# A Mamba block with a gated feed-forward: constant products ahead of the first transposes, dt projected from its high parts first, the last tile gated in halves on VectorE, and new instruction orders on four engines

### What does this kernel compute?

```
xn = layernorm(x)
# Mamba part
z, xBC, dt = split(xn @ W_in.T, [512, 1280])          # W_in: 1312 x 256
xs, B, C = split(silu(causal_conv(xBC, 4 taps) + bias), [512, 640])
dt = clip(softplus(dt + dt_bias), 0.001, 0.1)
dA_cs = cumsum(dt * -exp(A_log)) inside each chunk
y = (C B^T * exp(segment sums) * dt) xs  +  exp(dA_cs) * C @ previous_states  +  xs * D
y = y * silu(z)
y = y * rsqrt(mean(y * y) + eps) * norm_w
attn = y @ W_out.T                                     # W_out: 256 x 512
# feed-forward, weights through float8_e4m3
ffn = ((silu((xn @ gate) * gs) * ((xn @ up) * us)) @ down) * ds
out = x + attn + ffn
```

### What was edited?

Six things change. (1) TensorE multiplies constants, 18 times before the first transpose and 5 times before the first projection, into a bank used only later. (2) dt's projection is the first, and for the first half it waits for xn_hi only, then for xn_lo ahead of its last two matmuls. (3) The quarters of the squares are added in pairs as before, but each such addition waits for the sum of the tile before. (4) The last tile is added and gated on VectorE in two halves (`gate_last`) instead of once on VectorE and once on GpSimd; the output projection's first half waits for the first half. (5) The order of jobs is new on TensorE, ScalarE, VectorE and GpSimd. (6) The sharing of banks is new.

The core of the diff, with the orders at the start and the end of the lists:

```diff
 BANKS = [
-    [("xn_0", 0), ("dt", 0), ("conv_0", 0), ("gu", 2), ("conv_5", 1), ("dtok", 1), ("z_1", 1), ("xtok", 3),
...
+    [("xn_0", 0), ("dt", 0), ("conv_5", 0), ("xn_1", 1), ("conv_4", 1), ("down", 0), ("seg", 3), ("gu", 12),
...
+    [("z_0", 0), ("z_1", 0), ("z_2", 0), ("btcb", 1), ("gu", 1), ("gu", 5), ("s", 1), ("xtok", 1), ("gu", 10),
...
+    [("xn_0", 1), ("gu", 0), ("gu", 4), ("conv_1", 1), ("seg", 1), ("y", 0), ("inter", 1), ("gu", 15), ("z_2", 1),
...
-                "y": lambda: (skip_added, n + 1),
+                "y": lambda: (skip_added, n + 1 + (n == NN - 1)),
...
             def sum_quarters(n):
                 pool.wait_ge(square_ready, n + 1)
+                if n:
+                    pool.wait_ge(sqsum_ready, n)
...
# GpSimd's list
             add_magic(0, 0)
+            take_magic(0, 0)
+            add_magic(0, 1)
+            take_magic(0, 1)
+            add_magic(0, 2)
+            take_magic(0, 2)
+            add_magic(1, 0)
             reciprocal_std(1)
-            add_magic(0, 1)
             scaled_mean()
...
-            gated(7)
             reciprocal_rms(6)
+            reciprocal_rms(7)
             add_ffn(6)
             add_ffn(7)
-            reciprocal_rms(7)
...
+            def warm_up(count, to):
+                for _ in range(count):
+                    pe.matmul(to[:, 0:2 * P], tri[:, :], whole[:, :, :], start=True, stop=True)
...
-                if (k, t) == (0, 0):
-                    pe.wait_ge(const_in, 16)
...
                 pe.wait_ge(w_lo_ready, parts_in * KT)
-                pe.wait_ge(xn_lo_ready, (b + 1) * KT)
+                if (name, b) == ("dt", 0):
+                    pe.wait_ge(xn_hi_ready, KT)
+                else:
+                    pe.wait_ge(xn_lo_ready, (b + 1) * KT)
                 ops = [(w, a, k) for w, a in ((w_hi, xn_hi), (w_lo, xn_hi), (w_hi, xn_lo)) for k in range(KT)]
                 for n, (w, a, k) in enumerate(ops):
+                    if (name, b, n) == ("dt", 0, 2 * KT):
+                        pe.wait_ge(xn_lo_ready, KT)
...
-                    pe.wait_ge(y_ready, n + 1)
+                    pe.wait_ge(*(y_ready, n + 1) if n < NN - 1 else (last_half, 1))
+                elif n == NN - 1:
+                    pe.wait_ge(y_ready, NN)
...
# TensorE's list
+            pe.wait_ge(const_in, 16)
+            warm_up(18, bank[7])
             for i in range(4):
                 turn_xn(0, 0, i)
             for i in range(4):
                 turn_xn(0, 1, i)
-            convolved(0, 0)
+            warm_up(5, bank[7])
             dt_projection(0)
-            convolved(1, 0)
-            convolved(2, 0)
-            turn_xn(1, 0, 0)
-            convolved(3, 0)
...
+            for i in range(4):
+                convolved(i, 0)
             gates(0, 0)
-            turn_xn(1, 0, 3)
             convolved(4, 0)
...
             convolved(5, 0)
             gates(1, 0)
+            turn_xn(1, 0, 0)
+            turn_xn(1, 0, 1)
+            gates(2, 0)
+            turn_xn(1, 0, 2)
+            turn_xn(1, 0, 3)
+            gates(3, 0)
...
+            within_chunks(7, 3)
+            turn_inter(7)
             out_projection(6, 0)
             out_projection(6, 1)
-            within_chunks(7, 3)
             down(21)
-            turn_inter(7)
             sum_of_squares(6)
             down(22)
+            sum_of_last_squares()
             down(23)
             out_projection(7, 0)
-            sum_of_last_squares()
             out_projection(7, 1)
...
+            def gate_last(half):
+
+                n = NN - 1
+                src = wait_filled(dve, "y", n)
+                if half == 0:
+                    dve.wait_ge(skip_ready, n + 1)
+                    dve.wait_ge(sz_ready, NM * NB)
+                    dve.wait_ge(y_ready, n)
+                ms = slice(half * NM // 2, (half + 1) * NM // 2)
+                at = skipped[:, n % 2, ms, :].rearrange("p m l -> p (m l)")
+                dve.tensor_tensor(at, src[:, half * 2 * P:(half + 1) * 2 * P], at, ALU.add).then_inc(skip_added, 1)
+                dve.wait_ge(skip_added, n + 1 + half)
+                dve.tensor_tensor(sz[:, NB - 1, ms, S - P:S], skipped[:, n % 2, ms, :], sz[:, NB - 1, ms, S - P:S],
+                                  ALU.mult).then_inc(last_half if half == 0 else y_ready, 1)
...
# VectorE's list
-            weights_low("bcdt", 0)
...
             variance_eps(0)
+            weights_low("bcdt", 0)
             weights_low("bcdt", 1)
...
             xn_low(0, 0)
             token_stats(1, 0)
+            xn_low(0, 1)
             exponent_bits(0)
-            xn_low(0, 1)
-            token_stats(1, 1)
...
-            add_skip(7)
+            gate_last(0)
+            gate_last(1)
             mean_square(6)
+            result(6)
+            mean_square(7)
             ffn_result(6)
             ffn_result(7)
-            result(6)
-            mean_square(7)
             result(7)
```

More of the change, by code:

```diff
@@ L30 @@
 BANKS = [
[3 rows of a table removed]
[L34 to L40, removed]
@@ new lines @@
+    [("conv_1", 0), ("dtok", 0), ("conv_5", 1), ("conv_2", 1), ("conv_3", 1), ("dtok", 1), ("csT", 1), ("btcb", 3),
+     ("seg", 9), ("seg", 10), ("down", 2), ("xtok", 7), ("seg", 29)],
+    [("z_0", 0), ("z_1", 0), ("z_2", 0), ("btcb", 1), ("gu", 1), ("gu", 5), ("s", 1), ("xtok", 1), ("gu", 10),
+     ("gu", 13), ("btcb", 2), ("inter", 0), ("seg", 6), ("s", 5), ("seg", 13), ("btcb", 4), ("s", 9), ("seg", 16),
+     ("gu", 18), ("gu", 21), ("out", 2), ("y", 4), ("s", 13), ("seg", 28), ("seg", 30), ("y", 6), ("y", 7),
+     ("squares", 7)],
@@ L469, in _ @@
             add_magic(1, 2)
             take_magic(1, 1)
-            add_magic(2, 0)
             take_magic(1, 2)
-            add_magic(2, 1)
+            clear_xdiag()
+            for i in range(3):
+                add_magic(2, i)
+            fuse_low(0)
             take_magic(2, 0)
-            add_magic(2, 2)
             take_magic(2, 1)
+            fuse_low(1)
+            fuse_low(2)
+            cs_low(0)
+            decayed_x(0)
             take_magic(2, 2)
-            fuse_low(0)
@@ L479, in _ @@
-            clear_xdiag()
-            for i in range(1, 4):
+            d_times_x(0)
+            d_times_x(1)
+            fuse_low(3)
+            decayed_state(1)
+            for i in range(4, 7):
                 fuse_low(i)
[L482 to L485, removed]
+            decayed_state(2)
+            fuse_low(7)
+            decayed_x(1)
+            for i in range(8, 12):
                 fuse_low(i)
-            decayed_x(0)
@@ L488, in _ @@
[L488 to L492, removed]
-            cs_low(1)
[L494 to L499, removed]
+            decayed_x(2)
+            decayed_state(3)
+            gated(0)
+            decayed_state(4)
+            cs_low(1)
+            sum_quarters(0)
+            sum_halves(0)
@@ L500, in _ @@
             d_times_x(2)
             fuse_low(12)
[L502 to L505, removed]
             decayed_state(5)
+            gated(1)
             decayed_state(6)
-            decayed_x(4)
[L509 to L516, removed]
+            fuse_low(13)
@@ L527, in _ @@
[L527 to L530, removed]
+            d_times_x(4)
+            reciprocal_rms(0)
+            sum_halves(1)
+            add_ffn(0)
+            gated(3)
+            d_times_x(5)
+            decayed_state(10)
+            fuse_low(18)
+            sum_quarters(2)
+            fuse_low(19)
+            fuse_low(20)
+            reciprocal_rms(1)
+            sum_halves(2)
+            add_ffn(1)
+            sum_quarters(3)
@@ L802, in _ @@
-            for i in range(1, 4):
-                turn_xn(1, 1, i)
             convolved(5, 0)
             gates(1, 0)
+            turn_xn(1, 0, 0)
[4 more added lines that the diff above has]
+            gates(3, 0)
+            turn_xn(1, 1, 0)
+            turn_xn(1, 1, 1)
             tokens_of_b(0)
-            gates(2, 0)
+            turn_xn(1, 1, 2)
             tokens_of_b(1)
             gate_up(0)
+            turn_xn(1, 1, 3)
@@ L810, in _ @@
+            gate_up(1)
+            turn_dt(0)
+            gate_up(2)
             convolved(0, 1)
-            gate_up(1)
+            convolved(1, 1)
+            cumulative_da(0)
+            gate_up(3)
             dt_projection(1)
-            gate_up(2)
-            cumulative_da(0)
+            gate_up(4)
+            turn_tokens(0)
+            gate_up(5)
+            sums_of_da(0)
+            gate_up(6)
+            convolved(2, 1)
+            gate_up(7)
+            convolved(3, 1)
@@ new lines, in _ @@
+            tokens_of_b(2)
+            turn_dt(1)
+            turn_tokens(2)
+            from_states(0)
+            chunk_states(1)
+            turn_inter(0)
+            segments(1, 2)
+            cumulative_da(1)
+            sums_of_da(1)
+            from_states(1)
+            segments(1, 3)
+            tokens_of_b(3)
```

(284 more changed lines are left out.)

559 lines of the change are left out of this document (202 added, 357 removed), and 2 rows, old and new, of the table BANKS.

### What does the profiler show before the change?

One profiled execution on the slowest core, in us unless ns is written; L12 is line 12 of the kernel. 1 busy time (PEld: TensorE's weight loads), 2 busy tenths in 40 slices (PEclk: granted clock), 3 DMA queues, 4 the chain that ended last, 5 costly groups with the idle time before them and its releaser, 6 DMA issues.

```text
span 167.6 us, 3951 instructions
## 1 busy us (share of the span) xinstructions
PE 148.4 (89%) x1482; PEld 112.7 (67%) x1482; DVE 122.3 (73%) x236; ACT 107.0 (64%) x205; POOL 107.3 (64%) x120
## 2 busy tenths in 40 slices
PE   0056999599799999999999999999999999999973
PEld 0034766478698978575787856867765876586862
DVE  0689769998995699889887365866676968777341
ACT  3253699746578899599998993558644761547010
POOL 1113999999976511192597237928679797649753
PEclk9999999999999999999999999999999999999999
DMA  5999422000001000000000100000000003000111
GB/s 172 351 394 379 134 103 100 12 4 0 0 6 24 17 6 0 4 2 8 7 0 0 38 5 4 2 14 9 7 0 6 10 3 106 31 4 0 37 33 63
DMA packets 7539, 8.77 MB, mean 52 GB/s; under 512 B 2928, under 2 KB 6192, under 8 KB 7520
## 3 DMA queue, kind: packets, MB, share of 16 engines
q1 hardware_dynamic: 6960, 8.03, 14.4%
q10 hardware_dynamic: 560, 0.49, 0.9%
HBM read 7.27 MB, written 1.25 MB: 51 GB/s over the span
## 4 chain that ended last, share of the span: by engine, by line
PE 54%; POOL 20%; DVE 12%; issue 6%; DMA 2%; ACT 2%; POOLq 0%; SPq 0%; DVEq 0%
PE bank L648 9%; PE bank L754 8%; PE bank L733 6%; PE bank L662 5%; PE bank L709 4%; PE bank L599 4%; PE bank L697 4%; PE bank L721 4%; POOL xbc L360 4%; DVE xbc L1399 3%; POOL gate_q L365 2%; DMA mix<-in_w_bcdt 2%; POOL down_q L365 2%; POOL sz L360 2%; PE bank L581 2%
## 5 line engine op out<-in xcount | busy, mean ns | idle before, releaser
L404 POOL TENSOR_TENSOR fuse_lo<-fuse,fuse_hi 128x256 fp32r<-128x256 f32 x24 | 17.6, 734 | 21.5 <-ACT fuse_hi L1099 21.5
L1512 DVE TENSOR_TENSOR mix<-bank,btcb 128x512 f32<-128x512 f32 x32 | 21.8, 688 | 7.5 <-ACT bank L1121 7.2
L1399 DVE SCALAR_TENSOR_TENSOR xbc<-bank,par,xbc 128x511 f32<-128x511 f32 (+2 forms) x36 | 25.7, 739 | 0.6 <-ACT xbc L1048 0.4
L1121 ACT ACTIVATE bank<-bank 128x512 f32<-128x512 f32 x32 | 18.6, 584 | 10.6 <-PE bank L697 10.1
L599 PE MATMUL bank<-xn_hi,w_hi 128*128 128x512 f32 x44 | 16.0, 448 | 4.5 <-DVE xn_lo L1370 2.5
L422 POOL TENSOR_TENSOR xn<-state,decay_all 128x512 f32<-128x512 f32 x12 | 12.7, 1061 | 8.4 <-DVE state L1462 8.4
L1092 ACT ACTIVATE fuse<-bank,half_gscale 128x256 f32<-128x256 f32 x24 | 11.1, 472 | 10.9 <-PE bank L648 10.8
L754 PE MATMUL bank<-woT,sz 128*128 128x256 f32 x64 | 16.0, 390 | 1.1 <-POOL sz L432 1.1
L1489 DVE SCALAR_TENSOR_TENSOR fuse<-fuse,bank 128x256 f32<-128x256 f32 x24 | 10.0, 415 | 8.1 <-ACT fuse L1092 8.0
L1115 ACT ACTIVATE xdiag<-xdt 64x256 f32<-64x256 f32 x32 | 13.2, 412 | 3.3 <-PE bank L742 2.7
L662 PE MATMUL bank<-down_q,fuse_hi 128*128 128x256 f32 x48 | 14.0, 314 | 1.0 <-POOL fuse_lo L404 0.9
(11 more groups left out here) (131 smaller groups left out, 410.7 us busy)
## 6 DMA issues: line engine op xcount, KB each, us to landing
out<-x_sb SPq DMA_DIRECT2D x8, 128.0 KB, 1.8
x_sb<-in_x SPq DMA_DIRECT2D x3, 256.0 KB, 8.1
xbc<-in_gate_w SPq DMA_DIRECT2D x1, 768.0 KB, 7.9
xbc<-in_up_w SPq DMA_DIRECT2D x1, 768.0 KB, 9.8
sz<-in_down_w SPq DMA_DIRECT2D x1, 768.0 KB, 12.9
at_s<-in_seg_s SPq DMA_DIRECT2D x2, 304.0 KB
at_l<-in_seg_l SPq DMA_DIRECT2D x2, 304.0 KB
mix<-in_w_x SPq DMA_DIRECT2D x1, 512.0 KB, 6.3
```

The costliest lines, as they stand in the source:

```text
L404: pool.tensor_tensor(fuse_lo[:, k % 3, :], fuse[:, k % 3, :], fuse_hi[:, k % 3, :].bitcast(F32), ALU.subtract).then_inc(lo_ready, 1)
L1121: act.activation(src[:, :], src[:, :], ACT.Exp).then_inc(seg_exp, 1)
L1399: dve.scalar_tensor_tensor(out=xbc[:, b, i, k:S], in0=src[:, 0:S - k], scalar=convw[:, i, TAPS - 1 - k:TAPS - k], in1=xbc[:, b, i, k:S], o ...
L1512: dve.tensor_tensor(mix[:, n % 2, GM * q:GM * (q + 1), :], bank_of("seg", 4 * n + q)[:, :].rearrange("p (g t) -> p g t", g=GM), cb.unsquee ...
```

### What were the times without the change?

| | |
|---|---|
| time, median of 3 (lowest to highest) | 169.97 us (169.49 to 170.01) |
| the profiled execution's own time | 169.45 us |
| its span in the trace | 167.6 us |
| busy: PE, VectorE, ScalarE, GpSimd | 148.4, 122.3, 107.0, 107.3 us |
| TensorE idle before its first matmul | 9.4 us |
| TensorE busy in 40 to 60, 60 to 80, 80 to 100 us | 19.09, 19.70, 19.95 us |
| TensorE busy in 160 to 167.6 us | 3.84 us |
| constants: issued at, landed after | 1.28 us, 4.4 us |

### What did the forecast say?

Where the change acts, TensorE was taken to bound the kernel. The sum was 170.0 - 3.5 (gained ahead) - 1.0 (behind) + 0.7 (new waits) = 166.2 us, range 163.3 to 169.6.

### Did it help?

Run time went down by 2.5%.

The changed kernel took 166.73 us in the median of four executions (165.25 to 169.24), the kernel before 169.77 us beside it. Single executions of one kernel differ by up to 4 us here, with the mean granted clock of TensorE (1.0 and 1.0, 0.979 and 0.969 in the four of the changed kernel), so the ratio leaves out the two at the lower clock. It is 0.9746, with a 95% interval of 0.9722 to 0.9769: 2.5% faster, or about 165.4 us.

The account below looks back on a forecast made before the run.

Parts of the forecast that it names:

- Where TensorE is bound: From 100 to 120 us TensorE is busy all 20.00 us; time is won ahead or behind, or lost to a new wait inside.
- Products of constants: Ahead of the first transpose: 18 products should bring 12 projection matmuls to 2.4 GHz, about 2.5 us less.
- dt on high parts and the shorter statistics: At the first projections: early dt and a 0.46 us subtraction off the statistics' chain take about 2 us from a 2.52 us wait.
- The new wait: Near 25 us: the second half's normalised tokens come later, costing TensorE a wait of 2 to 3 us.
- Quantised weights near 34 us: Gate and up products need GpSimd's quantised weights, whose last piece ended at 36.44 us; they were expected near 34 us.
- The end, 1 us: Before the last result: about 1 us net from halved gating on VectorE, about 0.4 us sooner, and work moved into TensorE's idle time.
- the output projection moved ahead: At the end: the sixth output projection (1.9 us) and a down product fill TensorE's idle time, of more worth than halved gating.
- New waits in the dense middle, 0.7 us: In the dense middle: the new orders may open waits, for which 0.7 us was taken off the gain.

### Why the time came out near the prediction while its largest term had the wrong sign

The forecast was 166.2 us; the changed kernel took 165.25 and 165.52 us at full clock (ratio 0.9746, 0.9722 to 0.9769, about 165.4 us). The main cause is the earlier and fuller start of TensorE by the new orders: with the new orders and banks alone the span fell from 167.6 to 164.1 us, 3.5 of the 4.0 us that the whole change brought (by time 3.1 of 4.1 us).

The executions near full clock make a ladder:

| kernel | span, us | step | mean time, us |
|---|---|---|---|
| before | 167.6 | | 169.5 |
| before, only the start of VectorE's list new | 166.1 | -1.5 | 167.9 |
| all new orders and banks | 164.1 | -2.0 | 166.4 |
| with dt on high parts and the halved gating on VectorE too | 162.2 | -1.9 | 164.5 |
| with the 23 products of constants too (the changed kernel) | 163.6 | +1.4 | 165.4 |

The second step, 2.0 us, was not taken apart. The traces show in it a wait that the forecast did not name: TensorE stood still for 2.00 us at 31.12 us in the kernel before, and still 1.90 us with only VectorE's start new, until ScalarE had read a gate block out of its bank (sz). With all new orders this wait is 0.15 us, against 1.06 us of new waiting for z's low weights.

**Where TensorE is bound.** The forecast said that the dense stretch only shifts, so time is won ahead of it or behind it. For the stretch from 100 to 120 us that held: TensorE is busy 20.00 us before and after. The first product of gate weights started at 36.70 us before and at 34.87 us after, with one more projection of 1.4 us done by then and about 0.5 us of smaller work left for later: 2.7 us ahead of that point. From there to the last result about 1.3 us more were saved.

**Products of constants, said to save 2.5 us.** This is the step that failed. They did what was expected of the clock: the first projection matmuls take 0.23 us instead of 0.44 us. (Fourteen of them were slow before, not the twelve that the forecast counted.) The kernel is nevertheless 1.4 us faster without them by span (162.2 against 163.6 us; 0.9 us by time), for two reasons. First, the 18 products ran on TensorE until 9.64 us, though the first normalised tile was there before 8 us; without them the transposes began at 7.71 us. TensorE takes its list in order, so products that nobody needs hold back the transposes, and with them VectorE's and GpSimd's chains. Second, what the clock gave ran into a wait. The gate projections need the low part of z's weights, which VectorE had ready only at about 22.6 us: TensorE stood still for 3.17 us with the constants and for 1.41 us without. With 8 constants instead of 18 the transposes began at 8.11 us and the gates at 21.53 us, against 21.23 us without any: once the transposes are hardly held back, the faster clock still wins nothing at the start of the gate projections. In the old orders the constants brought 0.3 us (ratio 0.9983, 0.9967 to 0.9998): 1.7 us were still there when TensorE went on at 29.43 instead of 31.12 us, and 1.5 of them were lost because the clock then fell. The forecast took the price of slow matmuls as a saving without asking which event they would reach next, and didn't lay the length of the constants (18 of 0.21 us behind a transfer that lands near 5.7 us) beside the time at which the first tile would be ready.

**dt on high parts and the shorter statistics, said to save about 2 us of a 2.52 us wait.** Nearly the right size, wrongly split. The first projection came at 12.19 us instead of 14.22 us, in spite of the constants; without them at 10.78 us. The high parts alone are 1.0 us of that (11.79 against 10.78 us). VectorE's new start is the larger part: put alone into the kernel before, it moved the first projection from 14.22 to 11.91 us and the span by 1.5 us. The forecast counted the 0.46 us subtraction that left the way to the statistics. It missed that VectorE had also stood still for 0.91 us ahead of it, until ScalarE had made its operand, so that the variances came 1.66 us earlier (5.75 against 7.41 us), and that the second low part of the tokens goes ahead of 0.94 us of exponent bits.

**The new wait, foretold near 25 us for the second half's tokens.** There is a new wait of nearly the foretold 2 to 3 us, but another one: 3.17 us from 19.4 us on, for z's low weights. The wait for the second half's tokens was 0.2 us. The first of VectorE's two subtractions for these weights took 1.65 us instead of the 0.65 us that the like one took near 9 us: GpSimd's addition was running from 18.87 to 20.32 us, and the subtraction ended 0.55 us behind it. The Trainium skill, "SBUF — State Buffer", section "Who interferes with whom", says that a VectorE operation with both inputs in SBUF and a GpSimd operation that reads SBUF exclude each other on a shared read port; these two spans agree with it, and no run here took GpSimd's operation away.

**Quantised weights near 34 us.** Right as a time (the last piece was done at 34.09 us), not as a limit: TensorE's own work reached that place at 34.87 us. In the kernel before, too, TensorE came there at 36.70 us without standing still, 0.26 us behind the last piece.

**The end, 1 us.** The sum is near, its split is not shown. The halved gating is worth about 0.8 us from the first gate product to the last result (126.9 against 126.1 us), and the one execution at full clock with only the gating put back to GpSimd took a span of 164.7 us, 1.1 to 1.3 us more than the changed kernel. The forecast gave it 0.4 us, as four half operations against two whole ones; those are 1.74 against 2.04 us. It gains more because it leaves GpSimd's queue: back on GpSimd, the gating started 1.7 us after its sum was ready, behind the additions for the tile before. On VectorE the squares still started 0.7 us after the last half, as they waited for GpSimd's sum of the tile before. What the output projection moved ahead brought, which the forecast called of more worth, no run isolates.

**New waits in the dense middle, 0.7 us.** They came, but something paid for them. From the first gate product to about 15 us before the last result TensorE stood idle 1.3 us before and 2.3 us with the new orders alone, with new waits of 1.3 us near 60 us and 0.7 us for xdt among them; in the 15 us behind that it was 1.2 and 2.3 us. The 512 products of the mixing tile were busy 13.8 us before and are busy 10.3 us with the new orders, since they run in groups of mostly 32 instead of 16: a group of 16 holds TensorE for 0.36 us (155.99 to 156.35 us), one of 32 for 0.58 us (151.24 to 151.82 us), which gives an estimate of 2.2 us for all. The stretch from the first gate product to the last result fell from 128.3 to 126.9 us, of which the work moved across its start is about 0.9 us. That the longer groups were worth 2.2 us is read from the traces; no run changed them alone.

That the sum was close is in part luck. The constants were counted as 2.5 us gained and cost 1.4 us, a miss of 3.9 us. By the traces it was made good by what the forecast had at nothing or too low: the wait for ScalarE's read-out that vanished, the 0.91 us in front of the subtraction, the longer groups of mixing products, and the gating's place in GpSimd's queue.

### What carries over to other kernels?

Matmuls that only raise the clock must end before the first real operand is ready, and what they save is real only as far as the next event that TensorE waits for: find that event first, and price the saving by it. Where the middle of a kernel is dense, look for time in the order of the engine that feeds the first matmul: one subtraction and its 0.91 us wait for an operand taken out of VectorE's way to the first tile, and the second low part of the tokens put ahead of the exponent bits, were worth 1.5 us of 170. A subtraction or a gating costs its own length plus what its engine stands or works in front of it. When an early stage gets faster, look for the operand needed next, here the low part of z's weights, since the wait moves there, and the clock fell behind such waits in some executions.

### What did the runs show of the hardware?

**The clock can fall again behind a wait of 1.9 to 3.1 us, in some executions and not in others.** In the changed kernel's profiled execution TensorE stood still from 19.4 to 22.6 us and came back at full clock. With the gating put back, and a wait of 3.14 us at the same place, the granted clock read 0.85, 0.50 and 0.80 in the three stretches of 2 us that followed (22 to 28 us), and the matmuls of 512 columns took 0.43 us instead of 0.23 us, which is 1.2 GHz for 2.4 GHz. With 8 constants the same came behind a wait of 2.67 us, and in the old orders with constants behind one of 1.90 us, where it cost 1.5 us; the old orders with only VectorE's start new came through the same wait of 1.90 us at full clock. Two of the changed kernel's four executions, with mean clocks of 0.979 and 0.969, took 167.93 and 169.24 us; without constants, where the wait was 1.41 us, the four lay between 164.04 and 166.57 us. The Trainium skill, "TensorE: Matmul & The Clock Gate", section "What's actually happening", describes a clock gate of two levels that is opened by the array's activity and closed by idleness, with a point of change that varies from run to run; the two levels and the variation agree with these runs. That the shorter wait is what keeps the clock up is argued from these spreads; it was not isolated.

**Slow matmuls where the granted clock reads full.** In the kernel before, the projections from 14.22 to 19.48 us took 0.44 us each, though the granted clock stood at 1.00 in that stretch, while later drops, in other runs, to 0.50 are in the same column. The length of a known matmul, not the column, tells the clock of the first microseconds.
